# Mamba-2 block with a folded feed-forward on one core: all five engines' programs and the transfer queue in a new order

### What does this kernel compute?

```python
def _mamba2(x, Win, convw, convb, dtb, Alog, Dsk, normw, Wout):
    zxbcdt = x @ Win
    z, xBC, dt = jnp.split(zxbcdt, [D_INNER, D_INNER + CONV_CH], axis=-1)
    xBC = _silu(depthwise_causal_conv4(xBC, convw) + convb)
    xs, Bm, Cm = jnp.split(xBC, [D_INNER, D_INNER + NGROUPS * D_STATE], axis=-1)
    dt = jax.nn.softplus(dt + dtb)
    dA = jnp.exp(dt * -jnp.exp(Alog))
    def step(h, inp):                      # scan over the tokens
        h = dA_t[:, :, None, None] * h + einsum('bh,bn,bhp->bhpn', dt_t, B_t, x_t)
        return h, einsum('bn,bhpn->bhp', C_t, h)
    y = (ys + Dsk * xs) * _silu(z)
    y = y * rsqrt(mean(y * y) + 1e-05) * normw
    return y @ Wout
# block: out = concat(mamba_f(x), flip(mamba_b(flip(x)))) @ Wo + bo
x = x + block(layernorm(x))
x = x + (layernorm(x) @ W.T + b + (layernorm(x) @ V_r) @ C.T)
```

### What does the change do?

Only orders are changed: each function below lists the same instructions in another sequence. No instruction is added or dropped, and shapes, buffers and semaphores stay; the counts of uses of the two `mi` banks (START, LOOP) follow the new order on TensorE. In the reversed half-step VectorE now runs two `weights` and three `conv` ahead of the first `step`, and TensorE runs projections 0 to 3 ahead of the first `state`. In the forward half-step VectorE's first `step` stands behind five convolution steps and two `mix`. On ScalarE the functions (exp, ln, silu) are grouped otherwise. The cut leaves out the opening, the first and last scans, GpSimd and the later parts of two forward half-steps, which are reordered alike.

```diff
@@ -53,10 +53,10 @@
 
 
 FFN = ["t0", "t1", "f0", "f1", "t2", "t3", "f2", "f3"]
-START = ["a0", "a1", "dtm", "dtt", "w0", "w1", "w2", "w3", "w4", "w5", "w6", "w7", "0S", "0ST", "w8", "1S", "1ST",
-         "0bt", "0s0", "0s1", "0s2"]
-LOOP = ["1bt", "a0", "a1", "dtm", "1s0", "1s1", "0ss", "dtt", "1s2", "0o0", "0o1", "0S", "0ST", "0bt", "1ss", "1o0",
-        "0s0", "0s1", "1o1", "0s2", "1S", "t0", "1ST", "f0", "t1", "t2", "f1", "t3", "f2", "f3"]
+START = ["a0", "a1", "dtm", "dtt", "w0", "w1", "w2", "w3", "w4", "0S", "0ST", "w5", "w6", "w7", "w8", "0bt", "1S",
+         "1ST", "0s0", "0s1", "0s2"]
+LOOP = ["1bt", "a0", "a1", "dtm", "0ss", "dtt", "1s0", "1s1", "0o0", "1s2", "0o1", "0S", "0ST", "0bt", "1ss", "1o0",
+        "1o1", "0s0", "0s1", "1S", "1ST", "0s2", "t0", "t1", "f0", "f1", "t2", "t3", "f2", "f3"]
 LAST = ["1bt", "0ss", "0o0", "1s0", "1s1", "0o1", "1s2", "1o0", "1o1"]
 assert len(LOOP) % 2 == 0
 
...
@@ SyncE, turn: one pass of the loop @@
+                repeat_heads(0, 1, 3)
 
             def turn(it, more):
                 if more:
@@ -434,34 +434,34 @@
                 copy_c(it + 1, 0)
                 put_rows("loop", it, it + 1, 0)
                 repeat_heads(it + 1, 0, 0)
+                put_decays(it + 1, 0)
+                scatter(it + 1, 0)
                 repeat_heads(it + 1, 0, 1)
-                scatter(it + 1, 0)
                 repeat_heads(it + 1, 0, 2)
                 gather(it + 1, 0, 0)
-                put_decays(it + 1, 0)
                 gather(it + 1, 0, 1)
+                repeat_heads(it + 1, 0, 3)
+                repeat_decays(it + 1, 0, 0)
                 gather(it + 1, 0, 2)
                 gather(it + 1, 0, 3)
-                repeat_decays(it + 1, 0, 0)
-                repeat_heads(it + 1, 0, 3)
                 repeat_decays(it + 1, 0, 1)
+                put_rows("loop", it, it + 1, 1)
+                put_decays(it + 1, 1)
                 copy_c(it + 1, 1)
+                repeat_heads(it + 1, 1, 0)
+                repeat_heads(it + 1, 1, 1)
                 load_residual(it + 1)
-                put_rows("loop", it, it + 1, 1)
                 store("loop", it, it, 0)
-                put_decays(it + 1, 1)
-                repeat_heads(it + 1, 1, 0)
+                store("loop", it, it, 1)
                 scatter(it + 1, 1)
-                repeat_heads(it + 1, 1, 1)
-                store("loop", it, it, 1)
                 store("loop", it, it, 2)
+                repeat_heads(it + 1, 1, 2)
                 store("loop", it, it, 3)
                 gather(it + 1, 1, 0)
                 gather(it + 1, 1, 1)
                 gather(it + 1, 1, 2)
-                repeat_heads(it + 1, 1, 2)
+                repeat_decays(it + 1, 1, 0)
                 gather(it + 1, 1, 3)
-                repeat_decays(it + 1, 1, 0)
                 repeat_decays(it + 1, 1, 1)
...
@@ TensorE @@
@@ -723,55 +723,55 @@
                 scores(phase, it, b, 1)
                 wait_xnt(phase, it)
                 project(nxt, 0, 0)
+                project(nxt, 0, 1)
                 dt_project(phase, it)
-                project(nxt, 0, 1)
-                state(phase, it, b, 1, 0)
-                state(phase, it, b, 1, 1)
                 project(nxt, 0, 2)
                 squares(phase, it, b, 0)
                 dt_transposed(phase, it)
-                intra(b, 1, 0)
-                state(phase, it, b, 1, 2)
                 project(nxt, 0, 3)
+                state(phase, it, b, 1, 0)
+                state(phase, it, b, 1, 1)
                 mix(phase, it, b, 0, 0)
                 mix(phase, it, b, 0, 1)
+                state(phase, it, b, 1, 2)
+                intra(b, 1, 0)
                 intra(b, 1, 1)
                 inter(phase, it, b, 1, 0)
                 mix(phase, it, b, 0, 2)
                 mix(phase, it, b, 0, 3)
                 project(nxt, 0, 4)
                 sums(phase, it, nxt, 0)
+                s_transposed(phase, it, nxt, 0)
                 intra(b, 1, 2)
-                s_transposed(phase, it, nxt, 0)
+                project(nxt, 0, 5)
+                project(nxt, 0, 6)
                 intra(b, 1, 3)
                 inter(phase, it, b, 1, 1)
-                project(nxt, 0, 5)
-                project(nxt, 0, 6)
...
             def forward_scan(phase, it, b, last):
                 more = phase == "loop"
                 project(b, 1, 0)
                 project(b, 0, NT - 1)
-                b_tokens(phase, it, b, 0)
                 scores(phase, it, b, 0)
                 project(b, 1, 1)
+                b_tokens(phase, it, b, 0)
+                project(b, 1, 2)
                 squares(phase, it, last, 1)
                 mix(phase, it, last, 1, 0)
                 mix(phase, it, last, 1, 1)
-                project(b, 1, 2)
+                mix(phase, it, last, 1, 2)
+                mix(phase, it, last, 1, 3)
                 state(phase, it, b, 0, 0)
                 state(phase, it, b, 0, 1)
+                sums(phase, it, b, 1)
                 project(b, 1, 3)
-                mix(phase, it, last, 1, 2)
-                mix(phase, it, last, 1, 3)
+                project(b, 1, 4)
+                s_transposed(phase, it, b, 1)
...
@@ ScalarE @@
@@ -1036,37 +1036,37 @@
                 norm_high(phase, it, 0)
                 norm_high(phase, it, 1)
                 gate(b, 1, NT - 1)
+                decay(b, 1, 0)
                 decay_w(b, 1)
-                decay(b, 1, 0)
                 decay(b, 1, 1)
                 conv_start(nxt, 0, 0)
-                dt_bias(phase, it)
                 bound(b, 1, 2)
                 decay_e(b, 1)
+                dt_bias(phase, it)
+                bound(b, 1, 3)
                 conv_start(nxt, 0, 1)
-                bound(b, 1, 3)
                 decay(b, 1, 2)
+                bound(b, 1, 4)
                 decay(b, 1, 3)
                 conv_start(nxt, 0, 2)
-                bound(b, 1, 4)
                 soft_exp(nxt)
+                bound(b, 1, 5)
                 decay(b, 1, 4)
-                bound(b, 1, 5)
+                decay(b, 1, 5)
+                soft_log(nxt)
+                conv_end(nxt, 0, 0)
                 conv_start(nxt, 0, 3)
-                decay(b, 1, 5)
                 bound(b, 1, 6)
-                soft_log(nxt)
+                decay(b, 1, 6)
                 bound(b, 1, 7)
-                decay(b, 1, 6)
+                conv_start(nxt, 0, 4)
+                row_copy(phase, it, 0)
+                row_decays(phase, it, 0)
                 decay(b, 1, 7)
-                conv_end(nxt, 0, 0)
-                conv_start(nxt, 0, 4)
                 conv_end(nxt, 0, 1)
-                row_copy(phase, it, 0)
+                gate(nxt, 0, 5)
                 conv_end(nxt, 0, 2)
-                row_decays(phase, it, 0)
                 conv_end(nxt, 0, 3)
-                gate(nxt, 0, 5)
                 conv_end(nxt, 0, 4)
                 gate(nxt, 0, 6)
...
@@ -1151,56 +1151,55 @@
             def forward_scan(phase, it, b):
                 more = phase == "loop"
                 ahead = not (isinstance(b, int) and b == NB - 1)
+                conv_start(b, 1, 0)
                 bound(b, 0, 0)
-                conv_start(b, 1, 0)
+                gate(b, 0, NT - 1)
+                decay_e(b, 0)
+                decay_w(b, 0)
+                conv_start(b, 1, 1)
+                b_tokens(phase, it, 0)
                 bound(b, 0, 1)
-                b_tokens(phase, it, 0)
-                gate(b, 0, NT - 1)
+                conv_start(b, 1, 2)
                 decay(b, 0, 0)
+                bound(b, 0, 2)
+                bound(b, 0, 3)
                 decay(b, 0, 1)
-                bound(b, 0, 2)
-                decay_e(b, 0)
                 decay(b, 0, 2)
-                decay_w(b, 0)
-                bound(b, 0, 3)
-                conv_start(b, 1, 1)
                 bound(b, 0, 4)
+                bound(b, 0, 5)
                 decay(b, 0, 3)
-                bound(b, 0, 5)
-                conv_start(b, 1, 2)
                 decay(b, 0, 4)
+                bound(b, 0, 6)
+                bound(b, 0, 7)
                 decay(b, 0, 5)
-                conv_end(b, 1, 0)
-                bound(b, 0, 6)
-                conv_end(b, 1, 1)
+                decay(b, 0, 6)
                 conv_start(b, 1, 3)
-                decay(b, 0, 6)
-                norm2_scale(b - 1, 0)
-                norm2_scale(b - 1, 1)
-                bound(b, 0, 7)
-                norm2(phase, it, 0)
-                norm2_scale(b - 1, 2)
-                norm2_scale(b - 1, 3)
                 row_copy(phase, it, 1)
                 decay(b, 0, 7)
+                row_decays(phase, it, 1)
+                conv_end(b, 1, 0)
                 conv_start(b, 1, 4)
-                row_decays(phase, it, 1)
-                conv_end(b, 1, 2)
+                norm2_scale(b - 1, 0)
+                conv_end(b, 1, 1)
+                norm2_scale(b - 1, 1)
```

(214 more changed lines are left out.)

317 lines of the change are left out of this document (154 added, 163 removed).

### What does the profiler show before the change?

The page is one execution under the profiler, slowest core; times in us unless marked ns, Lnnn a source line. Parts: engine busy times, 40 slices in busy tenths (PEclk is TensorE's granted clock), DMA queues, the critical chain, the costliest instruction groups (busy, mean ns, idle before and its releaser), DMA issues.

```text
span 700.5 us, 13540 instructions
## 1 busy us (share of the span) xinstructions
PE 599.3 (86%) x4064; PEld 460.1 (66%) x4064; DVE 570.4 (81%) x1119; ACT 549.1 (78%) x1197; POOL 416.9 (60%) x427
## 2 busy tenths in 40 slices
PE   3894989897998969899898979989798979989696
PEld 2663767675785847677676757767576757758474
DVE  3987499886997879895998969987898959988553
ACT  4888778878887978969788877979689797888631
POOL 1105757585566954586575955578555965759622
PEclk9996999898998999989899999989999998999887
DMA  8455744829265581838548292646728383664800
GB/s 242 147 145 146 214 127 115 217 70 242 74 177 146 148 228 37 220 74 230 146 121 210 88 249 63 182 127 174 202 61 221 88 238 72 161 172 135 213 1 31
DMA packets 85018, 104.28 MB, mean 149 GB/s; under 512 B 8512, under 2 KB 63872, under 8 KB 84992
## 3 DMA queue, kind: packets, MB, share of 16 engines
q1 hardware_dynamic: 84992, 103.96, 54.9%
HBM read 76.15 MB, written 21.50 MB: 139 GB/s over the span
## 4 chain that ended last, share of the span: by engine, by line
DVE 27%; PE 24%; DMA 14%; issue 13%; SPq 10%; ACT 6%; POOL 4%; DVEq 0%; POOLq 0%; ACTq 0%
DMA yg<-tok_dram 9%; DVE xc L1391 7%; DMA tok_dram<-turned 5%; PE mi L649 5%; SPq L316 4%; DVE bs L1430 4%; PE py L608 3%; DVE turned L1403 3%; PE pj L522 3%; DVE xdt L1415 3%; PE pj L523 2%; PE pj L524 2%; DVE xres L1470 2%; PE mi L593 2%; POOL turned L1907 2%
## 5 line engine op out<-in xcount | busy, mean ns | idle before, releaser
L980 ACT ACTIVATE bs<-bs,s_all 128x128 f32<-128x128 f32 x512 | 162.2, 391 | 20.6 <-DMA bs<-rows_dram 18.8
L1391 DVE SCALAR_TENSOR_TENSOR xc<-pj,cw,xc 128x511 f32<-128x511 f32 (+2 forms) x240 | 172.5, 734 | 1.1 <-ACT xc L947 0.6
L522 PE MATMUL pj<-xnt_hi,w_hi 128*128 128x512 f32 x288 | 133.1, 462 | 10.8 <-DVE xnt_lo L1313 6.3
L1415 DVE TENSOR_TENSOR xdt<-yg,dt 128x256 f32<-128x256 f32 x128 | 74.5, 621 | 56.1 <-DMA yg<-tok_dram 55.5
L524 PE MATMUL pj<-xnt_hi,w_lo 128*128 128x512 f32 x288 | 119.9, 416 | 0.0
L523 PE MATMUL pj<-xnt_lo,w_hi 128*128 128x512 f32 x288 | 119.7, 416 | 0.0
L1930 POOL TENSOR_TENSOR yg<-yg,sz 128x512 f32<-128x512 f32 x60 | 76.5, 1284 | 72.0 <-DVE yg L1449 72.0
L649 PE MATMUL mi<-wc,yg 128*128 128x256 f32 x480 | 116.1, 397 | 0.0
L1907 POOL TENSOR_TENSOR turned<-xdt,w_end 128x512 f32<-128x512 f32 x48 | 51.2, 1066 | 97.3 <-DVE xdt L1415 97.3
L649 PEld LDWEIGHTS mi<-wc,yg 128*128 128x128 f32 x480 | 95.1, 201 | 16.6 <-issue 2.1
L522 PEld LDWEIGHTS pj<-xnt_hi,w_hi 128*128 128x128 f32 x288 | 57.8, 201 | 43.3 <-issue 22.5
(11 more groups left out here) (149 smaller groups left out, 1081.4 us busy)
## 6 DMA issues: line engine op xcount, KB each, us to landing
bs<-rows_dram SPq DMA_DIRECT2D x64, 512.0 KB, 5.9
tok_dram<-turned SPq DMA_DIRECT2D x64, 256.0 KB, 4.2
yg<-tok_dram SPq DMA_DIRECT2D x64, 256.0 KB, 4.4
es<-rows_dram SPq DMA_DIRECT2D x64, 192.0 KB, 6.5
xres<-in_x SPq DMA_DIRECT2D x8, 512.0 KB, 3.6
cc<-bcm SPq DMA_DIRECT2D x32, 128.0 KB, 2.4
out<-ot SPq DMA_DIRECT2D x32, 128.0 KB, 3.8
xin<-in_x SPq DMA_DIRECT2D x7, 512.0 KB, 8.7
```

The costliest lines, as they stand in the source:

```text
L522: pe.matmul(ps[:], hi(k), xnt_hi[:, k, :], start=(k == 0), stop=False)
L980: i = nc.scalar.activation(bs[:, h, Q * c:Q * c + Q], bs[:, h, Q * c:Q * c + Q], ACT.Relu, bias=s_all[:, d, 0, h, c:c + 1], scale=-1.0)
L1391: i = dve.scalar_tensor_tensor(xc[:, t, to], pj[bank][:, of], cw[:, d, t, KW - 1 - s:KW - s], xc[:, t, to], ALU.mult, ALU.add)
L1415: i = dve.tensor_tensor(to[:, z], of[:, z], by[:, z].unsqueeze(1).unsqueeze(3).broadcast_to([P, 2, KI, SQ]), ALU.mult)
```

### How fast was the old version?

| | before |
|---|---|
| median of 3 runs | 695.41 us (692.59 to 700.95) |
| the profiled execution: own time, span | 702.31 us, 700.5 us |
| PE, DVE, ACT, POOL busy | 86%, 81%, 78%, 60% |
| mean granted TensorE clock | 0.924 |
| DVE step L1415 waiting for the gathered tokens | 55.5 us in 28 waits |
| PE chunk states L593 waiting for GpSimd's decayed tokens | 38.0 us in 23 waits |
| POOL L1907 waiting for DVE L1415 | 97.3 us in 40 waits |

### What happened to the run time?

Change in run time: -5.8%.

The changed kernel takes 656.37 us (median of 4 runs, 653.4 to 656.53) against 695.29 us for the kernel before beside it: a ratio of 0.942, with a 95% interval of 0.9356 to 0.9484, or 39 us. The profiled execution spans 654.4 us at a mean granted TensorE clock of 0.971, where it was 0.924.

What follows compares the result with a forecast made beforehand. The prediction took chains between engines, the longest through x's tokens, to bound the pass; about 3 us kept of 4 to 5 gave 21 us over seven passes, 695 - 21 = 674 us; it predicted 675 us, between 658 and 700.

Steps and rivals of the forecast that it cites:

- the sum: Per pass of the loop: a ceiling of 4 to 5 us, of which about 3 us kept; seven passes give 21 us.
- The tokens as what bounds the pass: At a half-step's start: longest chain takes x's tokens through DRAM to VectorE, then over GpSimd to TensorE's chunk states.
- the gather's wait on VectorE: VectorE's first step: 3.53 us in the reversed half, 1.15 us in the forward; the moved work covers 3.53 us.
- TensorE's wait behind it: TensorE's first two states, reversed half: idle 1.85 and 1.08 us, 2.9 us a pass that should go.
- The forward half: VectorE's first step of the forward half-step: a wait of 1.15 us for the gather.
- The slow stretch behind TensorE's wait: TensorE's projections at 0.63 us a matmul instead of about 0.39; part of this goes, 1 to 2 us a pass.
- The table loads: ScalarE: ten function switches a pass become seven, three loads of 1.28 us go, 3.8 us in all; little of it counted.
- The way to the other side: Later outputs and gates give back 3 us and 2 more a pass, ending at 709 us; slower by over 1%: 0.17.
- a ceiling of 4 to 5 us: Per pass: most that TensorE's idle time and its slow stretch could give, cut to about 3 us for later outputs, gates and mix.

### Why was the prediction too small?

The kernel went from 695.3 to 656.4 us, 39 us faster; forecast were 675 us, 20 us faster, and at best 658 us. The direction was right, the size was not.

**The main cause.** The whole gain takes the engines' orders and the transfers' order together. The new transfer order on the old engines costs 36 us (731.9 us); the new engine orders with the old transfer order gain 15 us (680.7 us); both gain 39 us. Of the transfers one group accounts for all that the new order is worth on the new engines: with nothing but the reversed direction's rows put back behind the copies of C and the residual's load, the changed kernel took 685.9 us, some 30 us more. These rows are sums of the decays that go through DRAM; ScalarE builds the decay matrix from them. The residual's load waits for the last norm of the feed-forward, and the rows, though ready, were issued only behind it: in one pass 10.5 us after ScalarE had made them, of which SyncE stood 5.4 us for the residual. ScalarE then stood 3.4 to 3.9 us ahead of the reversed scan that follows each of the seven passes, 25.8 us in all, where the changed kernel has no such wait. In the kernel before, the old order of transfers did no such harm: there the rows were ready only 0.1 us ahead of the residual's issue (394.4 and 394.5 us in one pass). ScalarE's new order makes them early, and the new order of transfers lets them go. Which of the engines' moves give the other 15 us was not separated.

**The transfers, left out of the sum.** This is the step that failed. The prediction credited some 20 us, 3 us a pass, to moves on VectorE and TensorE, and gave the queue's new order nothing, without a reason. Measured with the old transfer order, the new engine orders gave 15 us; the other 24 us came with the transfers. In the profile before, SyncE's longest wait but one (us, times, longest) was that of the residual's load for the norm, with the rows queued behind it, and it was not followed up:

```profile
SPq L246 <- ACT xn L1000: 79.7, 7, 12.3
```

What it would cost could not be read there as a wait of ScalarE's: its 18.8 us for the heads' rows lay in the forward scans and in the last scan, and the wait ahead of the reversed scans opened only with the new engine orders. The diff shows both moves that matter, `row_copy` ahead of `norm2` on ScalarE and `put_rows` ahead of `load_residual` on SyncE.

**The tokens as what bounds the pass.** The prediction said that the gather's wait on VectorE, and TensorE's wait behind it, bound the pass, and that both would go. They nearly went: 55.5 to 0.6 us on VectorE, 38.0 to 11.3 us on TensorE, and the chain's share on transfers and their queue from 24% to 3%. But as a mechanism by itself it was not borne out. With the tokens' steps and states put late in the old orders, the wait fell to 18.2 us and the kernel took 705.2 us; with dt's transposition moved ahead of the states again in that edit, it fell to 19.1 us and the runs took 694.4 to 707.3 us. Other waits took the place of this one, that for the softplus among them (12.8 us before, 30.9 and 21.7 us in these two). With the tokens put early in the changed kernel it took 752.4 us. So in these three edits late tokens are needed by the new order and gain nothing without it.

**The forward half.** The sum gave it nothing, as VectorE waited only 1.15 us at its first step there. But TensorE stood there too, at its first two states; the kernel before, then the changed one:

```profile
376.20 0.65 PE L593 MATMUL mi<-turned,btok 128*64 128x256 f32 x4 [1.47 <-POOL turned L1907]
378.20 0.75 PE L593 MATMUL mi<-turned,btok 128*64 128x256 f32 x4 [1.35 <-DVE xres L1470]
```

```profile
352.42 0.65 PE L593 MATMUL mi<-turned,btok 128*64 128x256 f32 x4 [0.22 <-POOL turned L1905]
354.16 0.65 PE L593 MATMUL mi<-turned,btok 128*64 128x256 f32 x4 [1.08 <-DVE xres L1469]
```

The 2.8 us are 1.3 us after. Over ten half-steps the mean of the reversed ones and that of the forward ones both fell by 2.9 us.

**The clock.** The slow stretch behind TensorE's wait was put at 1 to 2 us a pass. By the windows TensorE was busy 1.9 us less in each half-step, 3.7 us a pass, nearly twice that. Yet this was not time to be had by itself: with TensorE's waits filled by matmuls of no use, the old kernel ran at a granted clock of 0.975, its half-steps stayed at about 40 us, and it took 691.3 us. TensorE wasn't what the half-step waited for; with the clock up it stood longer elsewhere, 9.4 us for VectorE's steps ahead of its outputs, where it was 3.4 us.

**The table loads.** Three fewer a pass were forecast, with little gain, and that is what came: a pass went from ten loads to seven, the whole run from 79 to 60, and three a pass added to the changed kernel gave 659.1 us, with an interval that overlaps. ScalarE had the room. The Trainium skill, "ScalarE: Activation LUTs", section "What ACT_TABLE_LOAD costs", states a measured load of about 1283 ns, and about 2.66 us in all with a drain for every switch to a different set. The trace agrees on the load, 1283 ns in the mean for every group of loads. It does not show the drain: in the kernel before the next instruction starts within 0.02 us of a load's end, and the load within 0.03 us of the one ahead of it, at every load but the first.

**The way to the other side.** Later outputs and gates were to give back the 3 us a pass and 2 more. GpSimd's wait for the outputs did stay, 76.1 us where 72.0 us was, but the time did not rise: a pass fell by 5.3 to 5.8 us. Whether the discount from a ceiling of 4 to 5 us to 3 us a pass was right stays open, as this fall holds the transfers' part too; with the old transfer order it was 15 us over seven passes, about 2 us a pass.

### What carries over to other kernels?

When orders of several queues are made anew at once, sum the waits of all queues, the transfer queue's own among them, before one chain is taken for the bound, and ask which inputs the new orders make ready sooner. One transfer that waited for its buffer here held up ready ones behind it, on the new engine orders only, so the old profile showed no engine waiting for them. An order is worth what the other queues' orders let it be; test it in corners, old and new against each other, as one part alone can lose what the whole gains. A lower clock behind a standing TensorE was here a sign of the wait more than a cost: filling the wait with useless matmuls shows which.

### What was not expected of the hardware?

With TensorE kept busy the granted clock stood at 1.00 in half-steps of a kernel where most showed 0.91 to 0.96, and the time fell by under 1%. The small operations of VectorE also vary with their place: the 128x32 subtraction of the decays took 725 ns in the mean before and 206 ns in the changed kernel, with the same shapes. By the timelines of VectorE and GpSimd it goes with what GpSimd does. In 15 of its 16 places before, a GpSimd operation was running when it started, and it took 0.52 to 0.95 us; at 363.61 us, say, it ended at 364.56, and the GpSimd operation beside it at 364.49. The sixteenth, and all 16 in the changed kernel, started while GpSimd ran nothing, and took 0.20 to 0.21 us. No run tried it by itself.
